# Attention: scores, maximum pass and masks as pairs of 64-row matmuls, each half into its own PSUM bank

## The edit

The keys are kept once (`kT`), without zeros. A score or maximum product of two heads is a pair of 64-row matmuls, one on each half of the array's rows, each into a bank of its own. The mask is laid out in both orders of row halves (`hide`, `identb`, two each, filled from two more tables that are loaded in the feed-forward before), and added by 64-row matmuls too. A pair of score blocks is issued in the even slots; a pair of maximum pieces is issued at the even piece. `sT` has three banks and `pf` three. The odd halves have a semaphore of their own.

```diff
-        SB, FB, LAG, QUAD = 2, 4, 1, 4
+        SB, FB, LAG, QUAD = 3, 3, 1, 4
...
-        kz = [sb(f"kz{i}", [P, G, HALF, L], BF16) for i in range(2)]
+        kT = [sb(f"kT{i}", [P, G, L], BF16) for i in range(2)]
...
             ("max0", 0, "dve", [-1] * 8, two_to_a_slot(13, 8),
-             [4, 5, 5, 6, 6, 7, 7, 8],
-             [2, 3, 3, 4, 4, 5, 5, 6]),
+             [4, 4, 5, 5, 6, 6, 7, 7],
+             [3, 3, 4, 4, 5, 5, 6, 6]),
...
             ("max1", 1, "dve", two_to_a_slot(-1, 16), two_to_a_slot(18, 16),
-             [8, 9, 9, 10, 11, 11, 12, 13, 13, 14, 15, 15, 16, 16, 16, 17],
-             [7, 8, 8, 9, 10, 10, 11, 12, 12, 13, 14, 14, 15, 16, 16, 17]),
+             [8, 8, 9, 9, 11, 11, 12, 12, 13, 13, 15, 15, 16, 16, 17, 17],
+             [7, 7, 8, 8, 10, 10, 11, 11, 12, 12, 14, 14, 15, 15, 17, 17]),
...
                 if kind == "kT":
-                    act.wait_ge(blank, 1 + 2 * (b % 2))
-                    kT = src[:, 0:G * P // 2].bitcast(BF16).rearrange("p (g n) -> p g n", g=G)
-                    act.activation(kz[b % 2][0:ROWS, :, 0, t * P:(t + 1) * P], kT[0:ROWS], ACT.Copy).then_inc(kz_half, 1)
-                    act.activation(kz[b % 2][ROWS:P, :, 1, t * P:(t + 1) * P], kT[ROWS:P], ACT.Copy).then_inc(tk, 1)
+                    act.activation(kT[b % 2][:, :, t * P:(t + 1) * P], src[:, 0:G * P // 2].bitcast(BF16).rearrange("p (g n) -> p g n", g=G),
+                                   ACT.Copy).then_inc(tk, 1)
...
-                if kind == "max0":
+                if kind in ("max0", "max1"):
+                    if n + 1 >= FB:
+                        pe.wait_ge(*take_no(n + 1 - FB))
...
+                    banks = [dst, pf[(n + 1) % FB]]
+                    per, width = (4, P) if kind == "max0" else (2, L)
+                    for w in range(per):
+                        pair = m // 2 * per + w
+                        for half in range(HALF):
+                            rows = slice(ROWS * half, ROWS * half + ROWS)
+                            pe.matmul(banks[half][:, w * width:(w + 1) * width], qTa[rows, pair, t * P:(t + 1) * P],
+                                      kT[b % 2][rows, pair // REP, 0:width], start=(w == 0), stop=False)
+                    for c in range(2):
+                        for half in range(HALF):
+                            rows, part = slice(ROWS * half, ROWS * half + ROWS), slice(ROWS * c, ROWS * c + ROWS)
+                            out = banks[half][part, :].rearrange("p (w s) -> p w s", w=per)[:, :, t * P:(t + 1) * P]
+                            mm = pe.matmul(out, identb[c != half][rows, part], hide[c != half][rows, 0:per, :], start=False, stop=True)
+                            if c == 1:
+                                mm.then_inc(odd_half_in_psum if half else front_in_psum, 1)
+                    return
...
-            def scores(g):
+            def score_pair(g):
...
-                if g >= SB:
-                    pe.wait_ge(probs_ready, g - SB + 1)
-                mm = pe.matmul(sT[g % SB][:, :], kz[b % 2][:, kv // 2, kv % 2, sbk * P:(sbk + 1) * P],
-                               qTb[b % 2][:, kv // 2, :, tt * P:(tt + 1) * P], start=True, stop=(sbk < tt))
+                if g + HALF > SB:
+                    pe.wait_ge(probs_ready, g + HALF - SB)
+                banks = [sT[(g + half) % SB] for half in range(HALF)]
+                for half in range(HALF):
+                    rows = slice(ROWS * half, ROWS * half + ROWS)
+                    mm = pe.matmul(banks[half][:, :], kT[b % 2][rows, kv // 2, sbk * P:(sbk + 1) * P],
+                                   qTb[b % 2][rows, kv // 2, :, tt * P:(tt + 1) * P], start=True, stop=(sbk < tt))
+                    if sbk < tt:
+                        mm.then_inc(scores_ready[half], 1)
                 if sbk == tt:
 
-                    mm = pe.matmul(sT[g % SB][:, :], hide[:, 0, :], identb[:, :].unsqueeze(1).broadcast_to([P, REP, P]),
-                                   start=False, stop=True)
-                mm.then_inc(scores_ready, 1)
+                    for c in range(2):
+                        for half in range(HALF):
+                            rows, part = slice(ROWS * half, ROWS * half + ROWS), slice(ROWS * c, ROWS * c + ROWS)
+                            mm = pe.matmul(banks[half][:, :].rearrange("p (i t) -> p i t", i=REP)[:, :, part], hide[c != half][rows, 0, :],
+                                           identb[c != half][rows, part].unsqueeze(1).broadcast_to([ROWS, REP, ROWS]), start=False, stop=(c == 1))
+                            if c == 1:
+                                mm.then_inc(scores_ready[half], 1)
```

More of the change, by code:

```diff
@@ L605, in attention_stage @@
         yT = sb("yT", [P, KD, P])
-        identb = sb("identb", [P, P], BF16)
-        hide = sb("hide", [P, HALF, P], BF16)
+        identb = [sb(f"identb{i}", [P, P], BF16) for i in range(2)]
+        hide = [sb(f"hide{i}", [P, REP, P], BF16) for i in range(2)]
         sT = [ps(f"sT{i}", [P, REP * P]) for i in range(SB)]
@@ L619, in attention_stage @@
         front_in_psum = sem("front_in_psum")
+        odd_half_in_psum = sem("odd_half_in_psum")
         taken = {"act": sem("taken_by_act"), "dve": sem("taken_by_dve")}
@@ L623, in attention_stage @@
         tables_ready = sem("tables_ready")
-        kz_half = sem("kz_half")
         rows_ready = sem("rows_ready")
         max_rows_ready = [sem(f"max_rows_ready{t}") for t in range(TS)]
-        scores_ready = sem("scores_ready")
+        scores_ready = [sem(f"scores_ready{i}") for i in range(HALF)]
         probs_ready = sem("probs_ready")
@@ L691, in place, with odd_half, in_no @@
             return next(n for n, f in enumerate(SEQ) if f[:4] == piece)
+        def odd_half(n):
+            return SEQ[n][0] in ("max0", "max1") and SEQ[n][3] % 2 == 1
+        def in_no(n):
+            return odd_half_in_psum if odd_half(n) else front_in_psum, sum(odd_half(i) == odd_half(n) for i in range(n + 1))
         block = ctx.enter_context(nc.Block())
@@ L701, in _ @@
                     for i in range(3):
-                        if i < 2:
-                            pool.memset(kz[i][:, :, :, :], 0.0).then_inc(blank, 1)
                         pool.memset(V[i][:, :, :, HD + 1:], 0.0).then_inc(blank, 1)
@@ L713, in normalise @@
                 if b >= 1:
-                    dve.wait_ge(front_in_psum, place("xnT", b - 1, 1, 0) + 1)
+                    dve.wait_ge(*in_no(place("xnT", b - 1, 1, 0)))
                 for q in range(TS):
@@ L720, in _ @@
             normalise(0)
-            dve.tensor_copy(identb[:, :], C["ident"]).then_inc(tables_ready, 1)
-            dve.tensor_copy(hide[:, :, :], C["hide"].unsqueeze(1).broadcast_to([P, HALF, P])).then_inc(tables_ready, 1)
+            for i, names in enumerate((("ident", "hide"), ("ident_swapped", "hide_swapped"))):
+                dve.tensor_copy(identb[i][:, :], C[names[0]]).then_inc(tables_ready, 1)
+                dve.tensor_copy(hide[i][:, :, :], C[names[1]].unsqueeze(1).broadcast_to([P, REP, P])).then_inc(tables_ready, 1)
             dve.memset(qs[:, :, :, TYPES * HD:], 0.0).then_inc(tables_ready, 1)
@@ L728, in _ @@
                 dve.memset(V[i][:, :, :, HD:HD + 1], 1.0).then_inc(tables_ready, 1)
-            dve.wait_ge(tables_ready, 8)
+            dve.wait_ge(tables_ready, 10)
             def front(n):
@@ L735, in front @@
                 src = pf[n % FB]
-                dve.wait_ge(front_in_psum, n + 1)
+                dve.wait_ge(*in_no(n))
                 tk, no = take_no(n)
@@ L773, in front @@
                 if kind == "max0":
-                    dve.tensor_reduce(top[:, 0, 4 * m:4 * m + 4], src[:, :].rearrange("p (h s) -> p h s", h=4), AX.X, ALU.max).then_inc(tk, 1)
+                    pairs = top[:, 0, :].rearrange("p (w h) -> p w h", h=HALF)[:, 4 * (m // 2):4 * (m // 2) + 4, m % 2]
+                    dve.tensor_reduce(pairs, src[:, :].rearrange("p (w s) -> p w s", w=4), AX.X, ALU.max).then_inc(tk, 1)
                 if kind == "max1":
-                    dve.tensor_reduce(top[:, 1, 2 * m:2 * m + 2], src[:, :].rearrange("p (h s) -> p h s", h=2), AX.X, ALU.max).then_inc(tk, 1)
+                    pairs = top[:, 1, :].rearrange("p (w h) -> p w h", h=HALF)[:, 2 * (m // 2):2 * (m // 2) + 2, m % 2]
+                    dve.tensor_reduce(pairs, src[:, :].rearrange("p (w s) -> p w s", w=2), AX.X, ALU.max).then_inc(tk, 1)
                 if (kind == "max0" and m == G * REP // 2 - 1) or (kind == "max1" and m == G * REP - 1):
@@ L831, in copy_q1 @@
                     if b >= 1:
-                        act.wait_ge(front_in_psum, place("qTb", b - 1, t, 1) + 1)
+                        act.wait_ge(*in_no(place("qTb", b - 1, t, 1)))
                     q1 = parts[:, 0, 0:H * HD].rearrange("p (h d) -> p h d", d=HD).unsqueeze(2).broadcast_to([P, H, 3, HD])
@@ L840, in front @@
                 src = pf[n % FB]
-                act.wait_ge(front_in_psum, n + 1)
```

(53 more changed lines are left out.)

## What the kernel has to compute

```python
# B = 4, T = 256, 32 query heads, 8 key heads, head size 8
q, k, v = split(xn @ wq.T, xn @ wk.T, xn @ wv.T); q, k = rope(q), rope(k)
scores = einsum('bhtd,bhsd->bhts', q, repeat(k, 4)) / sqrt(8) + causal_mask
y = einsum('bhts,bhsd->bhtd', softmax(scores), repeat(v, 4))
x = x + y.reshape(B, T, 256) @ wo.T
```

## The kernel as it stood

| what | value |
|---|---|
| time, median of 3 runs | 642.3 us (640.35 to 645.07) |
| profiled execution | 642.13 us, span 640.3 us |
| TensorE, VectorE, ScalarE busy over the span | 83%, 49%, 43% |
| score matmuls (L935) | 96, mean 386 ns |
| mask matmuls of the scores (L939) | 62 in the trace of 64, mean 387 ns |
| exponentials (L863) | 96, mean 598 ns |
| maximum reductions (L774, L776) | 32 and 64, mean 687 and 684 ns |
| attention stage, first scores to last exponential | 345 to 502 us |

### One profiled run, no edit

One profiled execution on the slowest core, in us unless ns is written; L12 is line 12 of the kernel. 1 busy time (PEld: TensorE's weight loads), 2 busy tenths in 40 slices (PEclk: granted clock), 3 DMA queues, 4 the chain that ended last, 5 costly groups with the idle time before them and its releaser, 6 DMA issues. The chain is left out here.

```text
span 640.3 us, 10391 instructions
## 1 busy us (share of the span) xinstructions
PE 533.3 (83%) x3928; PEld 303.6 (47%) x3936; DVE 313.1 (49%) x791; ACT 274.2 (43%) x470; POOL 155.3 (24%) x152
## 2 busy tenths in 40 slices
PE   4987799989679999996267797997988599999992
PEld 3754455554335565643134454544532246566551
DVE  3555486856436122222668777867743335122222
ACT  1865254533223283211044665765675242571120
POOL 6561547467212340003400000000000105230004
PEclk9999699999879999999569998998999999999997
DMA  6007710000076222101000000000000001331004
GB/s 221 1 24 249 305 25 13 25 8 25 6 325 263 99 91 75 42 17 54 28 2 1 1 1 1 1 2 0 1 1 2 2 1 57 92 100 45 29 26 131
DMA packets 23845, 38.30 MB, mean 60 GB/s; under 512 B 4464, under 2 KB 20592, under 8 KB 23408
## 3 DMA queue, kind: packets, MB, share of 16 engines
q1 hardware_dynamic: 22256, 33.38, 14.8%
q0 software_dynamic: 1536, 4.20, 2.1%
HBM read 25.63 MB, written 9.83 MB: 55 GB/s over the span
## 5 line engine op out<-in xcount | busy, mean ns | idle before, releaser
L863 ACT ACTIVATE att_probs<-att_sT 128x512 f32<-128x512 f32 x96 | 56.2, 598 | 34.9 <-PE att_sT L939 28.3
L453 PE MATMUL ffn_pd<-down_sb,ffn_hT 128*128 128x256 f32 x256 | 61.3, 382 | 2.8 <-ACT ffn_hT L398 2.7
L438 PE MATMUL ffn_gu<-gate_up_sb,ffn_xgT 128*128 128x512 f32 x128 | 58.4, 599 | 0.0
L438 PE MATMUL ffn_gu<-gate_up_sb,ffn_xnT 128*128 128x512 f32 x128 | 58.0, 596 | 0.0
L393 ACT ACTIVATE ffn_sg<-ffn_gu 128x512 f32<-128x512 f32 x36 | 21.7, 603 | 73.4 <-PE ffn_gu L438 61.4
L453 PEld LDWEIGHTS ffn_pd<-down_sb,ffn_hT 128*128 128x128 f32 x256 | 46.4, 190 | 13.9 <-issue 5.3
L250 DVE COPY ffn_xgT<-ffn_px 128x256 f32<-128x256 f32 x20 | 8.5, 425 | 77.4 <-PE ffn_px L527 77.4
L398 ACT ACTIVATE ffn_hT<-ffn_pt 128x512 f32<-128x512 f32 x36 | 21.5, 597 | 57.5 <-PE ffn_pt L550 57.5
L256 DVE TENSOR_TENSOR ffn_h<-ffn_sg,ffn_gu 128x512 f32<-128x512 f32 x36 | 24.7, 685 | 43.8 <-ACT ffn_sg L393 43.7
L776 DVE TENSOR_REDUCE att_top<-att_pf 128x2 f32<-128x512 f32 x64 | 40.5, 684 | 7.3 <-PE att_pf L924 6.9
L224 POOL DMA_INDIRECT ffn_yback<-slots_y,ffn_slot x16 | 15.8, 986 | 109.5 <-DMA slots_y<-ffn_yout 105.2
(11 more groups left out here) (287 smaller groups left out, 1051.2 us busy)
## 6 DMA issues: line engine op xcount, KB each, us to landing
gate_up_sb<-gate_up SPq DMA_DIRECT2D x1, 6144.0 KB, 22.1
down_sb<-down SPq DMA_DIRECT2D x1, 4096.0 KB, 21.0
gate_up_sb<-gate_up SPq DMA_DIRECT2D x1, 3072.0 KB, 11.7
ffn_xg<-slots_x SPq DMA_DIRECT2D x20, 128.0 KB, 2.1
slots_y<-ffn_yout SPq DMA_DIRECT2D x20, 128.0 KB, 1.7
slots_x<-zeros SPq DMA_DIRECT2D x1, 2176.0 KB, 8.8
gate_up_sb<-ssd_xdt SPq DMA_DIRECT2D x128, 16.0 KB, 1.8
ffn_rest_x<-slots_x SPq DMA_DIRECT2D x14, 128.0 KB, 2.4
```

Source lines behind the costliest of these rows:

```text
L438: mm = pe.matmul(gu[u][:, cols], lhsT(k), W["gate_up"][:, e, k, cols], start=(k == 0), stop=(k == KD - 1))
L453: mm = pe.matmul(pd[:, 0:D], hT[u][:, k, :], W["down"][:, e, k, :], start=(k == 0), stop=(k == KF - 1))
L863: act.activation(probs[g % PB][:, :], sT[g % SB][:, :], ACT.Exp).then_inc(probs_ready, 1)
```

## Timing with the edit

New time over old: 1.0353, so slower.

The kernel after the change took 663.46 us (median of 4 runs, 660.51 to 668.09), the kernel before in the same series 641.73 us: 1.0353 times as long, 95% interval 1.0298 to 1.0409. The profiled execution has a span of 658.7 us against 640.3. The first exponential of the attention starts at 342.9 us (before: 344.6) and the last at 517.8 (before: 501.4), so 18.1 of the 18.4 us lie between them. The mean granted clock (the share of the full 2.4 GHz that TensorE was granted; 1.2 GHz counts as 0.5) fell from 0.947 to 0.915.

A forecast was written before the change was run, and what follows sets the result against it. Attention takes some 185 of 640 us, with TensorE its fullest engine (100.6 us busy of 115 while fronts and scores run together). About 26 us shed, half given back, leaves 13 us saved: 629 us, range 612 to 644.

The forecast's parts named there:

- half of what TensorE sheds would come back as time: Attention stage: of about 26 us shed by TensorE, half is given back, mostly in the maximum phases, leaving 13 us.
- The last 24 blocks: Attention's last 24 slots, with no fronts: they should keep their share of the saving, about 4 us.
- The halves overlap: Attention's 64-row halves run together: 48 score pairs save 0.22 us each, 10.5 us; masks of 32 score pairs 7 us.
- The rival: Halves do not overlap, scores save nothing, doubled maximum-pass masks add 15 us: 657 us; slower by over 1% had chance 0.16.
- the sum of 26 us: TensorE work shed in attention: score pairs 10.5 us, their masks 7, max1 pairs 7, max0 pairs 2; about 26 us.
- max1 pair: Pair of maximum pieces in attention: falls from 0.66 to 0.44 us, 32 of them, 7 us saved.
- max0 pair: Maximum-pass pair with twice the q-k matmuls, half as wide, then 512-column masks: 0.88 to about 0.75 us, 16 save 2 us.

## Afterwards

### Why the prediction was wrong

The change turns attention's full-array matmuls on padded operands into pairs of 64-row halves, each half in a PSUM bank of its own, and takes one of the four banks of the front pieces (the products that prepare the next batch, with the maximum pass among them) for the scores. It was forecast to save 13 us: 26 us less work for TensorE, half of it given back to waits for the three front banks. It cost 21.7 us (663.46 us against 641.73).

**The main cause of the loss is that a pair of maximum pieces claims two of only three front banks.** TensorE cannot make the next pair before VectorE has reduced the first piece of the last one, and as it works in order, the scores behind that wait are late and ScalarE idles. TensorE's wait for those reductions rose from 1.7 to 21.1 us. With all pairs kept and the banks put back to four for the fronts and two for the scores, it fell to 6.5 us and the kernel took 649.66 us, 13.8 us less. The same three-and-three split without any pair took 645.2 us, so the split is dear only together with the pairs. The forecast named this wait and priced it at 13 us, close to those 13.8. That they lie so close is in part luck, since with two score banks the score pairs wait more: 10.3 us for the exponentials, against 5.2. Putting the banks back leaves 7.3 us of the loss, which the next points are about.

**The step that failed is that half of what TensorE sheds would come back as time.** TensorE did shed most of the 26 us: counted at the full clock (an estimate that halves its busy time at the lower clock), its work in the attention was 149 us before, 128 after the change and 128 with the four front banks, some 20 us less. But with the four front banks, and so with most of the waits for VectorE gone, the kernel still took 649.66 us, 7.3 us more than before. None of the 20 us came back. The last 24 blocks, in which no front pieces stand, were to keep 4 us, and kept nothing: from the last copy of transposed queries to the start of the last exponential it is 28.8 us before and 29.0 after. In the kernel with all pairs and four front banks, that stretch has 5.2 us less TensorE work at the full clock and lasts 1.6 us longer. TensorE's wait for the exponentials rose there from 2.1 to 6.8 us: the work that it shed became time in which it stands and waits.

**The clock was put at nothing, and it falls.** As TensorE stood waiting more, it was granted 1.2 GHz instead of 2.4 for longer. From the first exponential to the last it was busy 136.4 of 156.8 us before, at a mean clock of 0.98, and 130.1 of 174.9 after, at 0.90: some 7 us at the lower level before, 34 after, and 18 with the four front banks, where it was busy 124.1 of 162.7 us. One pair of traces shows a price: the last 24 blocks, with the same work, in pairs and with two score banks, took 31.0 us at the full clock and 39.2 at a mean of 0.70, so some 24 us at the lower level cost 8.2 us. At that rate (an estimate) the clock makes some 9 of the 18.1 us by which the stretch from the first exponential to the last grew after the change, part of them within the 13.8 us of the banks, and some 4 of the 5.9 us by which it grew with the four front banks. Filling the waits of the changed kernel with useless matmuls brought the mean clock from 0.915 back to 0.949, and the kernel took 671.44 us, 8 us more. That does not speak against the price, because the filler is up to 41 us of work itself.

**The halves overlap, as forecast.** Two 512-column score matmuls take 0.23 us together. The rival, that they would not overlap and the kernel would take 657 us, is false, although the time came out near it.

**The change of form was left out of the sum of 26 us, and takes a part of it.** The sum priced columns and weight loads, and the array does not go from one form to another for nothing. A 16-column matmul of 64 rows put ahead of 94 score blocks of the kernel before delays TensorE by 0.1 us on the way in and 0.1 on the way out, and the kernel took 649.77 us, where the same matmul on 128 rows gave 644.61. Counted in the traces, TensorE changes its form 188 times in the attention after the change and 48 times before, there into the PV matmuls and back. An estimate from these rows: 140 more, at 0.1 us each, are at most 14 us, less where TensorE would have stood anyway. The 20 us that TensorE shed are what is left with these changes counted in. A max1 pair was to fall from 0.66 to 0.44 us and takes 0.56; a max0 pair was to fall from 0.88 to 0.75 and takes 0.67. The Trainium skill gives no price for a change of form, but states in "TensorEngine Tiling (Array Packing)", section Key Properties, that changing the tiling mode drains TensorE. The gap of 0.1 us in the trace agrees.

**Score pairs are a loss of their own.** With the maximum pass left as it was, they cost 5.5 us with three score banks (650.68 against 645.2 us) and 10.3 us with two (652.65 against 642.32), in spite of the TensorE time they save. Most of it can be the clock. With two score banks the trace loses nothing until the last 24 blocks, and these take 39.2 us at a mean clock of 0.70, against 29.4 before at the full clock. With three, the clock from the first exponential to the last fell from 0.99 to 0.94, some 16 us more at the lower level, which at the rate above (an estimate) cost about the 5.6 us by which that stretch grew. The change of form, and that a pair has to wait until two banks are empty, act too; what each of them costs apart from the clock was not measured, and no kernel issued its blocks in pairs without a change of form.

### What to carry to other kernels

Row halves that need a bank each turn every PSUM buffer into half a buffer: count buffers in pairs before splitting. Four front banks, two pairs, cut the wait of the maximum pass from 21.1 to 6.5 us; two pairs for the scores as well were not tried. Price a packed matmul with its way into and out of the form: 0.1 us each way is nearly all of the 0.22 us that a single score pair without a mask saves. And look at what the stretch waits for: where engines hand over small pieces, less work on the busiest one need not shorten anything, and the thinner work can cost the full clock besides.

### What the runs showed of the hardware

- A change of the array's form costs about 0.1 us each way at the full clock (0.21 against 0.11 us, and 0.11 against 0.02). The way into the PV matmuls (128\*32), which the kernel before has too, costs as much: 0.20 us from the start of a 256-column matmul at 411.38 to that of the PV group at 411.58.
- Four 64\*64 matmuls, one in each quarter of the array, run at once. In the timeline after, four of 512 columns take 0.34 us to the next start, and that includes a change of form; one alone would need 0.22:

```profile
373.02 0.40 PE L934 MATMUL att_pf<-att_kT,att_qTa 64*128 64x128 bf16 x8
373.35 0.41 PE L940 MATMUL att_pf<-att_hide,att_identb 64*64 64x512 bf16 x4
373.69 0.39 PE L957 MATMUL att_sT<-att_qTb,att_kT 64*128 64x512 bf16 x2
```

- The last 24 blocks of the attention, the same work in two kernels, took 31.0 us at the full granted clock and 39.2 us at a mean of 0.70.
- A higher granted clock bought with useless work paid in neither kernel: 0.915 to 0.949 with 8.0 us more, 0.925 to 0.945 with 5.9 us more.
